# Row factor and mean of the second normalisation, moved within the second attention of a four-stage block

**Profiler page.** One profiled execution on the slowest core, in us unless ns is written; L12 is line 12 of the kernel. 1 busy time (PEld: TensorE's weight loads), 2 busy tenths in 40 slices (PEclk: granted clock), 3 DMA queues, 4 the chain that ended last, 5 costly groups with the idle time before them and its releaser, 6 DMA issues.

```text
span 77.5 us, 1349 instructions; the slowest of 8 cores (76.0 to 77.5 us)
## 1 busy us (share of the span) xinstructions
PE 62.7 (81%) x438; PEld 38.1 (49%) x438; DVE 52.7 (68%) x128; ACT 40.2 (52%) x168; POOL 30.0 (39%) x38
## 2 busy tenths in 40 slices
PE   5987895564944998899949969999799999898850
PEld 2324554343513783654318348787465554437430
DVE  0079889559999788878394996275989895154440
ACT  1510259999997800597606531069999921103300
POOL 6230009999999971222100002004795840002000
PEclk9999999999998579999999999999999999999999
DMA  0939999999700000000000000000000000000003
GB/s 1 284 37 313 290 302 364 303 374 351 263 6 0 0 4 0 0 0 0 0 0 8 0 0 0 0 0 0 0 0 0 13 0 0 0 0 0 0 0 135
DMA packets 2168, 5.91 MB, mean 76 GB/s; under 512 B 369, under 2 KB 881, under 8 KB 1778
## 3 DMA queue, kind: packets, MB, share of 16 engines
q1 hardware_dynamic: 2016, 5.82, 24.7%
q10 hardware_dynamic: 146, 0.02, 0.2%
HBM read 5.57 MB, written 0.26 MB: 75 GB/s over the span
## 4 chain that ended last, share of the span: by engine, by line
PE 41%; POOL 19%; DVE 15%; DMA 12%; issue 5%; ACT 2%; SPq 2%; DVEq 1%; ACTq 0%
DMA wf<-in_wf 12%; POOL ws L825 9%; POOL prob L810 9%; PE PT L228 6%; PE SC L298 5%; PE SC L351 4%; PE SC L211 4%; PE O L263 3%; PE O L282 3%; DVE probt L613 2%; PE SC L186 2%; PE A L333 2%; DVE nmax L602 2%; SPq L159 2%; PE A L263 1%
## 5 line engine op out<-in xcount | busy, mean ns | idle before, releaser
L440 ACT ACTIVATE prob<-SC,nmax 128x128 f32<-128x128 f32 x64 | 22.8, 424 | 3.3 <-DVE nmax L602 3.3
L810 POOL TENSOR_TENSOR prob<-prob,prec 128x512 f32<-128x512 f32 x14 | 14.9, 1084 | 7.9 <-DVE prec L607 7.9
L440 ACT ACTIVATION_READ_ACCUMULATOR prob<-SC,nmax 128x1 f32 x64 | 16.8, 266 | 0.0
L602 DVE TENSOR_REDUCE nmax<-SC 128x4 f32<-128x512 f32 x16 | 10.7, 676 | 2.4 <-PE SC L211 2.2
L228 PE MATMUL PT<-w,prob 128*128 128x128 f32 x56 | 9.9, 304 | 2.6 <-POOL prob L810 2.5
L805 POOL TENSOR_TENSOR rs<-ve,halfm 128x1 f32<-128x1 f32 x4 | 2.4, 605 | 22.6 <-DVE ve L542 22.6
L613 DVE COPY probt<-PT 128x512 f32<-128x512 f32 x14 | 9.4, 673 | 1.4 <-PE PT L228 1.1
L228 PEld LDWEIGHTS PT<-w,prob 128*128 128x128 f32 x56 | 6.4, 149 | 6.9 <-POOL prob L810 5.2
L825 POOL TENSOR_SCALAR ws<-wf,inv 128x512 f32<-128x512 f32 x4 | 7.1, 1782 | 5.9 <-DMA wf<-in_wf 5.9
L263 PE MATMUL O<-probt,v 128*32 128x128 f32 x96 | 5.3, 296 | 3.4 <-DVE probt L613 2.3
L186 PE MATMUL SC<-warm_src 128*128 128x512 bf16 x20 | 6.4, 474 | 0.9 <-POOL warm_src L832 0.9
(11 more groups left out here) (150 smaller groups left out, 107.5 us busy)
## 6 DMA issues: line engine op xcount, KB each, us to landing
wf<-in_wf SPq DMA_DIRECT2D x1, 1024.0 KB, 9.4
wq<-in_wq SPq DMA_DIRECT2D x1, 1024.0 KB, 13.6
wo<-in_wo SPq DMA_DIRECT2D x1, 1024.0 KB, 14.7
wkv<-in_wkv SPq DMA_DIRECT2D x1, 512.0 KB, 10.2
wlow<-in_wlow SPq DMA_DIRECT2D x1, 272.0 KB, 14.7
x<-in_x SPq DMA_DIRECT2D x1, 256.0 KB, 3.1
ctxn<-in_ctxn SPq DMA_DIRECT2D x1, 256.0 KB, 5.4
ctxt<-in_ctxt SPq DMA_DIRECT2D x1, 256.0 KB, 10.7
```

The source lines that it names most:

```text
L440: last = act.activation(prob[:, n % P_BUFS, h, :], SC[n % S_BANKS][:, h * P:(h + 1) * P], ACT.Exp, bias=nmax[:, n, h:h + 1], accum_out=psu ...
L602: dve.tensor_reduce(nmax[:, n, :], SC[n % S_BANKS][:, :].rearrange("p (h j) -> p h j", h=BH), AX_X, ALU.max, negate=True).then_inc(S["nmax ...
L810: pool.tensor_tensor(at, at, prec[:, n, :].unsqueeze(2).to_broadcast([P, BH, P]), ALU.mult)\
```

**Old kernel.**

| what | before |
|---|---|
| median of three runs (lowest, highest) | 80.49 us (79.09, 80.52) |
| time of the profiled execution | 79.32 us |
| its span on the slowest core | 77.5 us |
| TensorE busy | 62.7 us, 81% |
| VectorE busy | 52.7 us, 68% |
| ScalarE busy | 40.2 us, 52% |
| GpSimd busy | 30.0 us, 39% |
| mean of a row maximum (L602), 16 of them | 676 ns |
| mean of a copy of a transposed bank (L613), 14 | 673 ns |
| ScalarE scales the four chunks of the query weights (L490) | 32.47 to 35.02 us |
| ScalarE runs the second attention's exps with no wait | 50.99 to about 62.1 us |

**Task.**

```python
x = _layernorm(x)                      # (x - mean) / sqrt(var + 1e-5)
x = _rmsnorm(x, ln_w)                  # x * rsqrt(mean(x*x) + 1e-5) * ln_w
q = x @ wq.T; k = ctx @ wk.T; v = ctx @ wv.T
scores = einsum('bhqd,bhkd->bhqk', q, k) / sqrt(16)     # 32 heads, 8 of keys and values
attn = softmax(scores)
out = einsum('bhqk,bhkd->bhqd', attn, v) @ wo.T
x = x_before + tanh(g) * out
```

**Patch.** For the queries (banks 8 to 15) the factor r is no longer multiplied in. It is the scale of the exps, and the row maximum is multiplied by it in an operation of its own. The weights' column means (four matmuls, 512 columns out) become column sums in one column for each group (16 matmuls of one column), times -512 in a copy of four columns. The mean's own matmul in each query group goes; the row mean is spread by a matmul and a copy instead of the factor, and is added, times the column, as the queries leave PSUM. The second group's last three chunks come after the first scores, and VectorE's order changes with them.

```diff
--- before.py
+++ after.py
@@ -107,9 +107,9 @@
         zu = sb("zu", [P, DM], BF16); zq = sb("zq", [P, DM], BF16)
         x2 = sb("x2", [P, DM])
 
-        xht = sb("xht", [P, NCH, P]); wmean = sb("wmean", [P, DM]); mud = sb("mud", [P, P])
+        xht = sb("xht", [P, NCH, P]); nwm = sb("nwm", [P, REP]); nraw = sb("nraw", [P, BANKS, BH])
         q1 = sb("q1", [P, REP, P])
-        rsb = sb("rsb", [P, P]); k1b = sb("k1b", [P, BH, P]); v1 = sb("v1", [P, KV, SLOT])
+        mub = sb("mub", [P, P]); k1b = sb("k1b", [P, BH, P]); v1 = sb("v1", [P, KV, SLOT])
         o1 = sb("o1", [P, REP, P]); x3 = sb("x3", [P, DM])
 
         xlt = sb("xlt", [P, NCH, P])
@@ -127,7 +127,7 @@
         K0P, Q0P, V0P, KV1 = [A, O], [PT[1], PT[0]], A, A
         HALF = DM // 2
 
-        WQ1_MEAN, WLOW_MEAN, RSB = SC[3], PT[1], PT[0]
+        WQ1_MEAN, WLOW_MEAN, MUB = SC[3], PT[1], PT[0]
         WO, LG, LOWP, LS = SC[0], SC[3], PT[0], SC[1]
 
         Y, YQT, Z, XHT, XLT, UP = [SC[1], SC[0]], [SC[1], PT[1]], [A, SC[2]], [SC[1], SC[0]], [A, O], [SC[2], PT[1]]
@@ -136,9 +136,9 @@
 
         LD = {n: sem("ld_" + n) for n in ("x", "mask1", "cst", "w0", "ctxn", "maskb", "wf8", "wo0", "ctxt", "wkv1",
                                           "wq1", "wo1", "wlow", "wup")}
-        S = {n: sem(n) for n in """warm_set zeroed wq1_mean wmean mud wlow_mean wlow_c rsb_mm rsb mrow bn mv ve rs gain inv fac lim bqs identb erow
+        S = {n: sem(n) for n in """warm_set zeroed wq1_mean nwm wlow_mean wlow_c mub_mm mub mrow bn mv ve rs gain inv fac lim bqs identb erow
              xln0 k0_mm q0_mm k0 q0_first q0_second v0_mm v0 kv1_mm v1 k1b ws wa wt wu wq8 wq1
-             scores nmax probs probs_half prec prec_half norm norm_half probt_mm probt_mm_half probt pv
+             scores nraw nmax probs probs_half prec prec_half norm norm_half probt_mm probt_mm_half probt pv
              gelu y_mm y0 x1 yd ya ym yt yu yqt_mm yqt z_mm za ze zm zt zu zq x2
              xht_mm xht q1_mm q1 o1 wo_mm x3 xlt_mm xlt lg_mm low_mm lg nml el rl gup ls ls_mm lst up_mm xo out"""
              .split()}
@@ -221,7 +221,7 @@
                 if n >= T_BANKS:
                     pe.wait_ge(S["probt"], n - T_BANKS + 1)
                 if n == BANKS:
-                    pe.wait_ge(S["rsb"], 1)
+                    pe.wait_ge(S["mub"], 1)
                 if n == BANKS + 1:
                     pe.wait_ge(S["wlow_c"], 1)
                 for h in range(BH):
@@ -273,22 +273,22 @@
                 at = slice(h * HALF, (h + 1) * HALF)
                 mm(Q0P[h][:, 0:HALF], w0[:, WQ0:WQ0 + P], xln0[:, at], start=True, stop=True).then_inc(S["q0_mm"], 1)
 
-            def q1_mm(rep):
-                if rep >= 2:
-                    pe.wait_ge(S["q1"], rep - 1)
+            def q1_mm(rep, chunks=range(NCH)):
+
                 at = slice(rep * P, (rep + 1) * P)
-                for c in range(NCH):
+                for c in chunks:
+                    if c == 0 and rep >= 2:
+                        pe.wait_ge(S["q1"], rep - 1)
                     pe.wait_ge(S["xht"], c // 2 + 1)
-                    mm(QP1[rep % 2][:, 0:P], wq1[:, c, at], xht[:, c, :], start=c == 0, stop=False)
-                    if rep == 0 and c == NCH - 1:
-
-                        pe.wait_ge(S["rs"], 3)
-                        mm(RSB[:, 0:P], rs[:, 2:3].to_broadcast([P, P]), ident, start=True, stop=True)\
-                            .then_inc(S["rsb_mm"], 1)
-
-                pe.wait_ge(S["wmean"], 1)
-                pe.wait_ge(S["mud"], 1)
-                mm(QP1[rep % 2][:, 0:P], wmean[:, at], mud[:, :], start=False, stop=True).then_inc(S["q1_mm"], 1)
+                    last = mm(QP1[rep % 2][:, 0:P], wq1[:, c, at], xht[:, c, :], start=c == 0, stop=c == NCH - 1)
+                    if c == NCH - 1:
+                        last.then_inc(S["q1_mm"], 1)
+
+            def means_mm():
+
+                pe.wait_ge(S["mv"], 3)
+                mm(MUB[:, 0:P], mv[:, 2, 0:1].to_broadcast([P, P]), ident, start=True, stop=True)\
+                    .then_inc(S["mub_mm"], 1)
 
             def wo_mm(rep):
                 pe.wait_ge(S["o1"], rep + 1)
@@ -346,9 +346,11 @@
 
 
             pe.wait_ge(S["zeroed"], 4)
-            for c in range(NCH):
-                pe.wait_ge(S["wq1"], c + 1)
-                last = mm(WQ1_MEAN[:, :], share[:, :], wq1[:, c, :], start=c == 0, stop=c == NCH - 1)
+            for rep in range(REP):
+                for c in range(NCH):
+                    pe.wait_ge(S["wq1"], c + 1)
+                    last = mm(WQ1_MEAN[:, rep:rep + 1], wq1[:, c, rep * P:(rep + 1) * P], share[:, 0:1],
+                              start=c == 0, stop=c == NCH - 1)
             last.then_inc(S["wq1_mean"], 1)
 
 
@@ -382,9 +384,12 @@
                 last = pe.transpose(XHT[c // 2][:, c % 2 * P:(c % 2 + 1) * P], x2[:, c * P:(c + 1) * P], ident)
                 if c % 2 == 1:
                     last.then_inc(S["xht_mm"], 1)
-            q1_mm(0)
-            q1_mm(1)
+            q1_mm(0, range(0, 2))
+            means_mm()
+            q1_mm(0, range(2, NCH))
+            q1_mm(1, range(0, 1))
             score_pair(BANKS)
+            q1_mm(1, range(1, NCH))
             q1_mm(2)
             score_pair(BANKS + 2)
             q1_mm(3)
@@ -437,8 +442,10 @@
                 if n >= P_BUFS:
                     act.wait_ge(S["probt_mm"], n - P_BUFS + 1)
                 for h in range(BH):
+
+                    factor = {} if n < BANKS else {"scale": rs[:, 2:3]}
                     last = act.activation(prob[:, n % P_BUFS, h, :], SC[n % S_BANKS][:, h * P:(h + 1) * P], ACT.Exp,
-                                          bias=nmax[:, n, h:h + 1], accum_out=psum_[:, n, h:h + 1])
+                                          bias=nmax[:, n, h:h + 1], accum_out=psum_[:, n, h:h + 1], **factor)
                     if n % BANKS == BANKS - 1 and h == BH // 2 - 1:
                         last.then_inc(S["probs_half"], 1)
                 last.then_inc(S["probs"], 1)
@@ -498,7 +505,7 @@
                 act.activation(v1[:, s * BH:(s + 1) * BH, s * DH1:(s + 1) * DH1], vals[:, s, :, :], ACT.Copy)\
                     .then_inc(S["v1"], 1)
             act.wait_ge(S["wq1_mean"], 1)
-            act.activation(wmean[:, :], WQ1_MEAN[:, :], ACT.Copy).then_inc(S["wmean"], 1)
+            act.activation(nwm[:, :], WQ1_MEAN[:, 0:REP], ACT.Copy, scale=-float(DM)).then_inc(S["nwm"], 1)
             act.wait_ge(S["yd"], 1)
             act.wait_ge(S["rs"], 2)
             act.activation(ym[:, :], yd[:, :], ACT.Abs, scale=rs[:, 1:2]).then_inc(S["ym"], 1)
@@ -514,8 +521,9 @@
                 act.wait_ge(S["xht_mm"], h + 1)
                 act.activation(xht[:, 2 * h:2 * h + 2, :], XHT[h][:, 0:HALF].rearrange("p (c i) -> p c i", c=2),
                                ACT.Copy).then_inc(S["xht"], 1)
-            act.wait_ge(S["rsb_mm"], 1)
-            act.activation(rsb[:, :], RSB[:, 0:P], ACT.Copy).then_inc(S["rsb"], 1)
+            act.wait_ge(S["mub_mm"], 1)
+            act.activation(mub[:, :], MUB[:, 0:P], ACT.Copy).then_inc(S["mub"], 1)
+            act.wait_ge(S["rs"], 3)
             for n in range(BANKS, 2 * BANKS):
                 probs(n)
                 if n == 2 * BANKS - 3:
@@ -573,7 +581,11 @@
             def queries1(rep):
 
                 dve.wait_ge(S["q1_mm"], rep + 1)
-                dve.tensor_tensor(q1[:, rep, :], QP1[rep % 2][:, 0:P], rsb[:, :], ALU.mult).then_inc(S["q1"], 1)
+                if rep == 0:
+                    dve.wait_ge(S["mub"], 1)
+                    dve.wait_ge(S["nwm"], 1)
+                dve.scalar_tensor_tensor(out=q1[:, rep, :], in0=mub[:, :], scalar=nwm[:, rep:rep + 1],
+                                         in1=QP1[rep % 2][:, 0:P], op0=ALU.mult, op1=ALU.add).then_inc(S["q1"], 1)
 
             def last_sums(n):
 
@@ -599,8 +611,16 @@
 
             def row_max(n):
                 dve.wait_ge(S["scores"], n + 1)
-                dve.tensor_reduce(nmax[:, n, :], SC[n % S_BANKS][:, :].rearrange("p (h j) -> p h j", h=BH), AX_X,
-                                  ALU.max, negate=True).then_inc(S["nmax"], 1)
+                scores = SC[n % S_BANKS][:, :].rearrange("p (h j) -> p h j", h=BH)
+                if n < BANKS:
+                    dve.tensor_reduce(nmax[:, n, :], scores, AX_X, ALU.max, negate=True).then_inc(S["nmax"], 1)
+                else:
+                    dve.tensor_reduce(nraw[:, n - BANKS, :], scores, AX_X, ALU.max, negate=True).then_inc(S["nraw"], 1)
+                    dve.wait_ge(S["nraw"], n - BANKS + 1)
+                    if n == BANKS:
+                        dve.wait_ge(S["rs"], 3)
+                    dve.tensor_scalar(nmax[:, n, :], nraw[:, n - BANKS, :], rs[:, 2:3], None, ALU.mult)\
+                        .then_inc(S["nmax"], 1)
 
             def sums(n):
                 dve.wait_ge(S["probs"], n + 1)
@@ -736,19 +756,16 @@
```

(7 more changed lines are left out.)

**Outcome.** Change in run time: +6.8%.

The changed kernel took 85.53 us (median of five runs, 84.29 to 86.41) against 80.41 us for the kernel before. The ratio is 1.068, 95% interval 1.057 to 1.080: slower by 6.8%, far outside the forecast range of 79.0 to 81.2 us. Medians here are over all executions and ratios over the fast ones alone (no die behind the other at a lower granted clock, none over 1.5% above the fastest), so a ratio is not the quotient of two medians.

A forecast was written before the change was run, and what follows sets the result against it. The start of the second attention was taken as bound by latency: about 1.2 us earlier, less 0.7 on VectorE, leaves 0.5; `ym` 0.1 to 0.2 later leaves 0.3 to 0.4 us gained. Predicted 80.1 us, range 79.0 to 81.2.

The forecast's parts named there:

- The failed step: Second attention: a bank's exps on ScalarE take about 1.4 us, against 1.5 us of VectorE, so VectorE becomes the limit.
- the counter-case of 81.6 us: Column sums at full weight-load pace, fp8 layer 0.8 us late, TensorE's clock falls, VectorE eats the whole 1.2 us gain.
- The exps: Second attention on ScalarE: exps run without a gap, about 1.4 us a bank, with no added time listed for their scale.
- The column sums: After the last scaled weight chunk: 24 instructions instead of two, perhaps 0.1 us each; `ym` 0.1 to 0.2 us later.
- its other pace: Column sums at the pace of chunk instructions, 1.16 us for eight: 3.3 us, ending at 38.3 instead of 37.2.
- The earlier start: Start of second attention: first queries 0.8 us earlier, first scores and first exp each about 1.2 us earlier.
- VectorE's added operations: Second attention: eight dependent small operations, about 0.2 us each, 1.6 us in all; a bank then costs VectorE 1.5 us.
- the lead: The first exp's gain of about 1.2 us in the second attention; about 0.7 us lost to VectorE, leaving 0.5 us.

**Why the prediction was wrong.**

The kernel went from 80.4 to 85.5 us, where 80.1 was forecast. The failed step is the one that took the exps at "about 1.4 us" a bank of four and so left out the price of their new operand; beside it, the column sums were mis-sized, and the fall of the clock that they bring was put only into the counter-case of 81.6 us.

**The exps (wrong, and left out of the sum).** The forecast took a factor in the exp as free and looked for the limit on VectorE. An exp with its scale read from SBUF starts 0.435 us after the last one, not 0.345, and ScalarE runs 32 of them almost without a gap: 32 x 0.09 = 2.9 us, and the stretch of exps grew from 11.45 to about 14.4 us. Adding this operand alone, as a column of ones, to the kernel before made it 3.8% slower. On the slowest core this is the largest single stage of the loss.

**The column sums (size wrong, clock missed).** The forecast had the size `ym`, on which the fp8 layer's quantisation waits, 0.1 to 0.2 us later. It counted 24 instructions after the last scaled chunk of weights and took perhaps 0.1 us each for a single column, a figure that no row gave. There are 26 (13 products of two instructions); they took 3.16 us, 0.12 each, so even at full clock the sums end 0.9 us later and `ym` starts 0.5 us later. (At its other pace, 1.16 us for eight, its 24 would have been 3.5 us and not the 3.3 it wrote.) Worse, TensorE's granted clock fell to its lower level during or after them on all eight cores: eight matmuls that only keep TensorE running and stand ahead of the next transposes took 3.46 instead of 1.91 us, and on some cores the sums themselves were stretched, by up to 1.3 us. With 128 moving columns in the same 16 products the clock stayed up and the kernel was 3.3% over the kernel before instead of 6.8%; with the four old matmuls it was 2.9% over. From the Gelu just ahead of the sums to x2 the changed kernel took 14.2 to 15.8 us over the cores, with 128 moving columns 13.37, with the four old matmuls 12.34. So the length of the 16 products costs 1.0 us on every core, and the clock 0.9 to 2.4 us more.

**The earlier start (right, a little too large).** Scores were to start 1.2 us earlier relative to x2 and did so by 1.14. The first exp was to follow by as much and came 0.85 us earlier, since the added operation on the maximum lies on that path too; without it the first exp came 1.12 us earlier.

**VectorE's added operations (right in direction, too small, hidden by the exps).** The forecast saw 0.7 us of the lead lost to them, with a bank at 1.5 us of VectorE's time. That sum put the maximum and the copy at 0.6 us each, where the means before were 0.676 and 0.673; with these a bank comes to 1.65. Alone the operations would cost 1.9 us: without the scale operand but with the operations, the exps took 12.7 us, 1.59 a bank, and x3 came 0.6 us later behind them. In the changed kernel ScalarE is slower still, so this cost does not show. That is why taking out the operand alone gave back only about 1.3%, while in the kernel with the old column means taking out both brought the ratio from 1.029 to 0.989.

**The main cause, then,** is two costs. The scale operand adds about 2.9 us on ScalarE, with VectorE's added operations right below it; the two together are about 4% of the time. The one-column matmuls, which last longer than the old four and drop TensorE's clock, add 1.9 to 3.4 us against those four; with them put back the kernel ran nearly 4% shorter. Put alone into the kernel before, they cost 2.2% (interval 1.0 to 3.5). The part that was meant to help, the earlier start, is real, 0.9 us, and too small for either.

On two of eight cores, the slowest among them, the clock fell once more behind the long exps and x3 came 1.6 us later. In the profiled executions no such fall is seen on any of the 24 cores where the exps take 11.4 to 11.6 us (the kernel before, that kernel with one-column matmuls, and the change without column sums, operand and second operation), one on the 8 with 12.7 us, and nine on the 32 with 14.4 us. So it goes with a longer stretch of exps; which property of the work sets it off was not isolated.

**What to carry to other kernels.**

A scale read from SBUF was not free on ScalarE: 0.09 us for each of 32 exps. Count the instructions that get one, above all where that engine runs without gaps. Here the factor in four copies of the queries, as the kernel before has it, was cheaper than 32 operands and eight operations on the maxima: with these, and the old column means, the kernel was 2.9% slower, although its scores start earlier. Before fewer columns are sent through TensorE, ask what the stretch does for the clock and not only how long it lasts; where an engine's order puts other work behind fillers, their length at the lower level is what counts (here 3.46 against 1.91 us for eight). When two engines are close to the same limit, as here with exps at 1.8 us a bank above VectorE at 1.6, undo both costs together: undoing one shows only the gap to the next.

**What the runs showed of the hardware.**

- The operand's price is 0.09 us for each exp of 128 x 128, the same with `rs` (527 ns a record) and with a column of ones (525 against 391 ns). The Trainium skill, "ScalarE: Activation LUTs", section "What ACT_TABLE_LOAD costs", states about 93 ns for each [128,1] pointer operand of an ACTIVATE; the traces agree.
- TensorE can be shown as busy 2.00 of 2 us and still lose its clock. In the changed kernel the granted clock fell from 1.00 to 0.54 behind one-column matmuls, and it fell in that stretch on all eight cores of each of the three kernels that have them; with the same weight loads and 128 moving columns it stayed at 1.00 on all eight cores.
- VectorE's operation on four columns lasts 0.23 us with the factor read from SBUF and 0.17 with a constant, but 0.50 to 0.87 us at times. In the records these end with GpSimd's product: 57.99 + 0.87 = 58.86 us beside GpSimd's end at 58.84. A reciprocal of the same size within such a product keeps 0.16 to 0.18 us. The Trainium skill, "GPSIMD Engine Reference", section "1. Specifications", names SBUF interfaces shared with VectorE, with contention for instructions in a 2-port mode or with two SBUF inputs. The stretched operation has one SBUF input beside a constant, and no row shows its mode; no run took the product away, so the cause stays argued.
